# A node pass followed by an edge layer: the edge layer's matrices, row gathers and boundary sums issued one step earlier, and the key comparisons spread over more steps

## The chip, the cores and the metric

One core of one Trainium2 chip runs the whole program. The metric is device time in microseconds (us) of one execution; lower is better. TensorE is called PE below, VectorE DVE, ScalarE ACT, GpSimd POOL and SyncE, which issues most transfers, SP. A line of the kernel is written L320.

## The reference

There are 10000 nodes with 512 features and 2500 edges (src, dst), sorted by dst. Four graph layers follow one another, each with a residual sum and a layer norm. Cut to what matters here:

```
x = norm(x + L0(x))    # sage: h = relu(mean over in-edges of x[src] @ W1l + b1 + x @ W1r); the same once more on h
x = norm(x + L1(x))    # ten steps of a weighted diffusion over the edges
x = norm(x + L2(x))    # graph attention over the edges, then norm, a narrow feed-forward, norm
x = norm(x + L3(x))    # equivariant convolution over the edges, gates, linear maps
```

Only nodes that an edge touches need the edge terms. A node without edges goes through the four layers with its own row alone.

## The kernel before

**Two parts.** The node pass computes all 10000 rows as if they had no edges. Then four edge layers (L0 to L3 in the code) compute the rows of the 2500 edges' nodes and put them in the output. Rows lie in tiles of 125, four tiles to a group of 500: 20 groups of nodes (NG), 20 tiles of edges (ET) in five groups (EG).

**The node pass is a pipeline of five stages.** Stage A (first layer) works on group s in step s, B on group s - 1, L on s - 2, C on s - 3, S on s - 4. So there are 24 steps, 0 to 23; steps 20 to 23 have no A any more and drain the pipeline. Steps 0 to 5 and 14 to 23 are written out, steps 6 to 13 are a loop of two steps a turn (`node_steps`). Each engine has its own function (`pe_step`, `act_step`, `dve_step`, `pool_step`, and `step` in the SP block), in which the order is written by hand; semaphores count what is done. In a step PE runs, in order: two tiles of the hidden layer (`a_p1`, L304), the feed-forward sums of stage L (`b_f`, L334 and L337), two more hidden tiles (`a_p2`, L304), transposes (`b_t`, L296), gates (`c_g1`, L311), transposes (`a_t`), L360, `c_g2`, the four tiles of the second matmul (`a_o1`, `a_o2`, L320), transposes of stage L's rows (`c_x`) and the output maps (`c_o`, L414 and L417). The results go through two rings of four PSUM banks; ring "t" is emptied by ACT (mostly L501 and L509), ring "r" by DVE (L629 for `a_o1` and `a_o2`, L665 for `b_f`, L640 and L643 for `c_o`). L650 and L656 on DVE are the squares of stage C, L615 and L633 are norm statistics, L622 prepares the root that ACT takes (L541 and others). POOL adds a bias to the input rows of the next group (L751, four tiles) and prepares three terms of stages B and L (L758, L760, L764). The last DVE copy-out of an output group, L640, waits until the store of the group before (L270, L271) has landed, since both use the one block O.

**Beside the node pass the edges are sorted.** In steps 0 to 5 the kernel counts, for both key arrays (q = 0 is dst, q = 1 is src), how many keys are smaller and equal. A histogram is made by one-hot matmuls in step 0, DVE turns it into a table (`dve_key_table`), SP stores the table, and POOL looks up all 40 tiles in it by indirect DMA (`pool_look_up`, L491), eight in each of steps 1 to 5, at the end of its step. DVE counts equal keys inside a tile (`dve_own_tiles`, a cast and 20 instructions of L458 per key array) and in all tiles before it (`dve_compare`, L465; the tile number t gives its width, t x 125). COUNTED says in which step and at which of two places which tiles are compared. In step 14 records are built from it (`dve_records`) and scattered in steps 14 to 17; in step 18 they are back.

**The table's path in step 0.** PE makes the histogram, `a_t`, `a_o1`, then a small matmul (L434), and waits for the semaphore value BEFORE, which DVE gives when it has copied the small matmul's result (L480). Between the running sums (L474) and that copy DVE runs `dve_own_tiles(1)`.

**The start of the first edge layer is in the drain.** Three things are prepared there. ACT makes 20 diagonal matrices (L515) at the start of step 21 (BUILD0), PE spreads them (`pe_build`, L1197, five matmuls into ring banks) and DVE compares them into the selection matrices S and M (`dve_build`, L1169 to L1179). In step 22 (ENDS0) DVE makes the boundary weights (`dve_boundary_weights`), PE sums the rows at tile boundaries (`pe_boundaries`, L925, 40 matmuls) from gathered rows of x, and DVE copies them out (`dve_b_evac`); PE's `c_o` waits for that. SP copies them next to the gathered rows in step 23 (`sp_ext`). POOL gathers the 20 tiles of x rows (L1047) after its last node work. Then `pe_L0` works through its jobs: rows of segments (L935) through ACT (L963) into the matmul L955. All of it shares one block of SBUF, the arena, whose parts are named by offsets (`at(offset, shape)`); the edge layer's buffers lie on node buffers that are done.

Of the kernel before, what the change touches and what calls it, by code (L numbers as in the profile page):

```python
# [5 lines left out]
P = 125  # L6
TG = 4
# [38 lines left out]
def gnn_kernel(nc, x, x_cols, cols, rows, b1_row, wsmall, w32, w_ffn, w_left, ident_in, w_r1, w_r2, w_l1, w_l2, w_q, w_k, w_v, w_o,  # L46
               keys, key_cols, rec_in, earlier_in, digits_in, later_in, mask_in, abs_in, out):
    ctx = ExitStack()
    with ctx:
# [96 lines left out]
        def grows(dram, g):  # L146
# [19 lines left out]
        LOOP_START, LOOP_END = 6, NG - 6  # L166
        COUNTED = {(1, 0): (0, 1, 14), (1, 1): (0, 14, ET), (2, 1): (1, 1, 14), (3, 1): (1, 14, 16), (4, 1): (1, 16, 18),
                   (5, 1): (1, 18, ET)}
# [87 lines left out]
        def sp_second_loads(sp):  # L256
            sp.dma_start(rowv[:, R_LN1G:R_END, :], rows[R_LN1G:R_END].partition_broadcast(128)).then_inc(s_rows, 16)
            sp.dma_start(ws[:, :], wsmall).then_inc(s_w2, 16)
            sp_rows(sp, 1, 1)
            sp.wait_ge(counts, TABLE)  # L260
            sp.dma_start(key_table.rearrange("(h l) q -> h l q", l=LO), tab).then_inc(key_dma, 16)
# [12 lines left out]
        def pe_step(pe, c, st_, s, par):  # L274
# [121 lines left out]
            if isinstance(s, int) and s == ENDS0:  # L396
                pe.wait_ge(NR_sb, st_.count("c_o"))
                pe.wait_ge(bn0, 1)
                pe_boundaries(pe, c, Bd[:, :], lambda t: V0[:, t, :], D, lambda g: e0_x[g].full(16 * TG))
# [53 lines left out]
        def dve_own_tiles(dve, q):  # L453
            dve.wait_ge((keys_in, key_dma)[q], 16)
            nc.vector.tensor_copy(keys_f[q], keys_f[q].bitcast(I32)).then_inc(counts, 1)
            for t in range(ET):
                dve.wait_ge(counts, OWN[q] + t + 1)
                nc.vector.scalar_tensor_tensor(junk_v[:, 0:P], keys_f[q][:, t * P:(t + 1) * P], key_of(own_key, q, t),  # L458
                                               ones[:, :], ALU.is_equal, ALU.mult,
                                               accum_out=in_own[:, q, t:t + 1]).then_inc(counts, 1)  # L460

        def dve_compare(dve, q, lo, hi):
            for t in range(lo, hi):
                dve.wait_ge(counts, TABLE + (ET - 1) * q + t - 1)
# [3 lines left out]
        def dve_key_table(dve):  # L468
# [9 lines left out]
            dve_own_tiles(dve, 1)  # L478
# [8 lines left out]
        def pool_look_up(pool, lo, hi):  # L487
            pool.wait_ge(key_dma, 32)
# [7 lines left out]
        def act_step(act, st_, s, par):  # L496
# [15 lines left out]
            if isinstance(s, int) and s == BUILD0:  # L512
                act.wait_ge(rec_done, 2)
                for t in range(ET):
                    i = nc.scalar.activation(diag0(t // TG)[:, t % TG, :], ident[0:P, 0:P], ACT.Identity,  # L515
                                             scale=RD[:, t, Q_DST:Q_DST + 1])
                i.then_inc(s_end, 1)
# [32 lines left out]
            if has(s, "A"):  # L550
                if later(s):
                    act.wait_ge(A["z"], 4 * s)
                for k in range(KC):
                    evac("a_t", k, hT[:, k, :], func=ACT.Relu, bias=col(C_L0B1 + k))
            if has(s, "B"):
# [42 lines left out]
        def dve_step(dve, c, st_, s, par):  # L598
# [77 lines left out]
            if has(s, "L"):  # L676
# [13 lines left out]
                if isinstance(s, int) and s == LAG["L"] + 1:  # L690
                    dve.wait_ge(key_dma, 32)
# [54 lines left out]
        def pool_step(pool, st_, s, par):  # L746
# [5 lines left out]
            if has(s, "B"):  # L752
                if later(nB):
# [25 lines left out]
        hist_in, hist_ps, key_dma, looked_up = (sem(k) for k in "digits_in histogram second_keys_in_then_table_put counts_in".split())  # L779
        DIGITS, ONEHOT, OWN = 2, 2, (4, 4 + (ET + 1) + 4)  # L780
        HIST = OWN[0] + ET + 1
        RUNNING = HIST + 2
        BEFORE = OWN[1] + ET + 2
        TABLE = BEFORE + 1
        COMPARED = TABLE + 2 * (ET - 1)
# [282 lines left out]
        BUILD0, ENDS0 = NG + 1, NG + 2  # L1068

        def diag0(g):  # L1070

            return at(14336 + GR * g if g < 4 else 26624, [TG, P], P)
# [144 lines left out]
        ZZ0 = at(16384, [ET, D], P)  # L1217
        PR0 = [at(26624 + G4 * k if k < 3 else 14336, [TG, D], P) for k in range(4)]
        FT0 = [at(32768 + 2000 * k, [KC, GR]) for k in range(2)]
        BF0, b1row = at(37800, [D], NB), at(37280, [D], P)  # L1220
# [38 lines left out]
        def sp_L0(sp, c):  # L1259
# [9 lines left out]
            for g in range(EG):  # L1269
# [11 lines left out]
                store(sp, X2d, E, g, PR0[1], x2_put)  # L1281
# [58 lines left out]

        def pool_L0(pool, c):
# [14 lines left out]
            for t in range(ET):  # L1356
                gather(V0[:, t, :], x, idd[:, 1, t:t + 1], e0_x[t // TG])
            pool.wait_ge(C["xg"], 3 * NG)
            parts(0)
            pool.wait_ge(C["o"], 4 * NG)  # L1360
            for g in range(1, 4):
                parts(g)
# [80 lines left out]
        def dve_L0(dve, c):  # L1443
# [11 lines left out]
            for kind, g in JOBS0:  # L1455
# [19 lines left out]
                else:  # L1475
# [11 lines left out]
                    dve_two_norms(dve, c, Zg, PR0[0], PR0[1])  # L1487
# [39 lines left out]
        def pool_L1(pool, c):  # L1527
# [9 lines left out]
            for g in range(EG):  # L1537
                sources(g)
# [1296 lines left out]
        def _(sp):  # L2835
# [7 lines left out]
            for q, done in enumerate((keys_in, key_dma)):  # L2843
# [4 lines left out]
            def step(st_, s, par):  # L2848
# [10 lines left out]
                if isinstance(s, int) and s == ENDS0:  # L2859
                    sp.wait_ge(bn0, 1)  # L2860
                    sp_segment_ends(sp, Sx, Sd)
# [11 lines left out]
                if isinstance(s, int) and s == NG:  # L2873
# [36 lines left out]
        def _(dve):  # L2910
# [10 lines left out]
            dve_key_table(dve)  # L2921

# [22 lines left out]
        def _(pool):  # L2945
            pool.wait_ge(b_in, 16)

            def step(st_, s, par):
# [11 lines left out]
            pool.wait_ge(A["t"], 4 * NG)  # L2960
            pool.wait_ge(A["p_put"], 32 * NG)
            pool.wait_ge(A["z_put"], 32 * NG)
            pool.wait_ge(rec_done, 2)
# [78 lines left out]
```

## Time and profile before

| | us |
|---|---|
| three runs | 2792.57, 2794.45, 2796.85 |
| median | 2794.45 |
| profiled execution | 2790.6 |
| its span, first to last instruction | 2788.8 |
| PE busy | 2287.9 (82%) |
| DVE busy | 1795.4 (64%) |
| ACT busy | 1008.8 (36%) |
| POOL busy | 1134.5 (41%) |
| mean granted PE clock | 0.900 |

The profile is of one execution. Times in it count from its first instruction. PE's busy share is time with a matmul in flight, which says nothing of how full the array is. A busy engine bounds nothing by itself: the chain of waits, followed back from the last instruction, tells which work the end hung on. In a timeline row the bracket holds the idle time of the engine before the instruction and what ended it. "x4" says that four like instructions were merged.

### The profile page before, as it was taken

How to read it: one execution, taken by the hardware profiler on the slowest of the kernel's cores; microseconds unless marked ns; L12 is line 12 of the kernel's file. 1: busy time of each engine (PE TensorE's matmuls, PEld its weight loads, DVE VectorE, ACT ScalarE, POOL GpSimd, SP SyncE). 2: the span in 40 equal slices, each digit the busy share in tenths (PEclk: the TensorE clock that was granted, in tenths of full speed). 3: DMA queues.
4: the chain of work that ended last, by engine and by line, in shares of the span. 5: the costliest groups of instructions: out<-in, count | busy, mean ns of one | idle time of the engine just before them, and what ended most of it. 6: DMA issues, size and time to landing. Idle time of an engine off the chain costs nothing.

```text
span 2788.8 us, 29062 instructions
## 1 busy us (share of the span) xinstructions
PE 2287.9 (82%) x9582; PEld 1194.7 (43%) x9582; DVE 1795.4 (64%) x3856; ACT 1008.8 (36%) x1735; POOL 1134.5 (41%) x869
## 2 busy tenths in 40 slices
PE   7989999999999669997076767539999798388786
PEld 3445555555555435543031212114444554154465
DVE  7989878788878661345853343453657758648753
ACT  1345555554454531220432222231111132266553
POOL 1857463545684544400734655631220201133222
PEclk9999999999999889998578888869999698599898
DMA  6343533343433246415745556571220302222221
GB/s 218 96 117 100 141 104 118 103 119 109 117 109 104 78 118 159 131 54 177 221 116 151 140 148 171 140 213 30 57 62 19 83 2 60 75 74 80 57 57 53
DMA packets 214541, 298.54 MB, mean 107 GB/s; under 512 B 100006, under 2 KB 100501, under 8 KB 213018
## 3 DMA queue, kind: packets, MB, share of 16 engines
q1 hardware_dynamic: 108186, 213.98, 25.6%
q0 software_dynamic: 106240, 83.12, 12.1%
q8 instruction: 62, 1.02, 0.2%
q14 instruction: 53, 0.43, 0.0%
HBM read 171.66 MB, written 160.65 MB: 119 GB/s over the span
## 4 chain that ended last, share of the span: by engine, by line
PE 58%; DVE 17%; issue 7%; POOL 7%; DMA 6%; ACT 5%; SPq 0%; POOLq 0%; DVEq 0%; ACTq 0%
PE bank L320 9%; PE bank L1957 8%; PE bank L304 7%; PE bank L955 7%; POOL arena L1550 4%; PE bank L2553 3%; PE bank L296 3%; PE bank L935 2%; PE bank L311 2%; DMA arena<-y_table,ids 2%; POOL arena L1047 2%; PE bank L312 2%; PE bank L2436 2%; PE bank L417 2%; DVE lst L993 2%
## 5 line engine op out<-in xcount | busy, mean ns | idle before, releaser
L1047 POOL DMA_INDIRECT arena<-x_table,idd x120 | 151.2, 1260 | 640.7 <-DVE arena L2223 155.1
L1550 POOL DMA_INDIRECT arena<-y_table,ids x180 | 229.8, 1277 | 159.1 <-DMA y_table<-arena 107.0
L1957 PE MATMUL bank<-arena 128*125 128x512 f32 x640 | 292.6, 612 | 1.5 <-ACT arena L963 0.8
L304 PE MATMUL bank<-arena 128*125 128x512 f32 x640 | 284.5, 598 | 8.7 <-DMA ident<-ident_in 8.7
L1604 PE MATMUL bank<-arena 125*125 125x512 f32 x360 | 208.6, 709 | 100.5 <-DMA arena<-y_table,ids 96.2
L320 PE MATMUL bank<-arena 128*125 128x512 f32 x640 | 280.8, 596 | 10.2 <-DVE arena L480 8.4
L1778 DVE SCALAR_TENSOR_TENSOR arena<-arena,v,bank 125x512 f32<-125x512 f32 x180 | 134.3, 746 | 194.0 <-PE bank L1604 186.3
L758 POOL TENSOR_TENSOR arena<-arena,rowv 125x512 f32<-125x512 f32 x80 | 99.5, 1279 | 355.4 <-DVE arena L686 256.7
L963 ACT ACTIVATE arena<-bank 128x500 f32<-128x500 f32 (+1 forms) x210 | 114.5, 591 | 290.8 <-PE bank L935 144.7
L955 PE MATMUL bank<-arena 128*125 128x512 f32 x480 | 208.7, 592 | 0.0
L1655 ACT ACTIVATE bank<-arena 125x512 f32<-125x512 f32 x180 | 107.5, 600 | 272.1 <-DVE arena L1778 267.1
L320 PEld LDWEIGHTS bank<-arena 128*125 128x125 f32 x640 | 120.5, 189 | 164.0 <-issue 151.6
L1957 PEld LDWEIGHTS bank<-arena 128*125 128x125 f32 x640 | 120.7, 194 | 154.5 <-issue 151.4
L304 PEld LDWEIGHTS bank<-arena 128*125 128x125 f32 x640 | 117.9, 189 | 160.6 <-issue 154.3
L1604 PEld LDWEIGHTS bank<-arena 125*125 125x125 f32 x360 | 68.6, 214 | 240.8 <-issue 174.3
L501 ACT ACTIVATE arena<-bank,colv 128x500 f32<-128x500 f32 x220 | 139.4, 715 | 34.3 <-PE bank L312 31.8
L615 DVE BATCH_NORM_STATS2 st<-arena 125x6 f32<-125x512 f32 x240 | 148.2, 680 | 2.7
L907 PE MATMUL bank<-ident,arena 125*128 125x125 f32 x640 | 82.4, 285 | 74.5 <-DMA arena<-x_table,idd 70.6
L760 POOL TENSOR_SCALAR arena<-arena,q 125x512 f32<-125x512 f32 x80 | 140.3, 1767 | 0.0
L969 ACT ACTIVATE lsr<-lsr 125x4 f32<-125x4 f32 (+1 forms) x55 | 11.3, 205 | 348.4 <-DVE lsr L1002 316.6
L955 PEld LDWEIGHTS bank<-arena 128*125 128x125 f32 x480 | 88.9, 188 | 110.4 <-issue 110.1
L296 PEld LDWEIGHTS bank<-ident,arena 125*128 125x128 f32 x960 | 111.0, 157 | 45.0 <-issue 34.0
(402 smaller groups left out, 4397.0 us busy)
## 6 DMA issues: line engine op xcount, KB each, us to landing
y_table<-arena SPq DMA_DIRECT2D x36, 896.0 KB
p_table<-arena SPq DMA_DIRECT2D x25, 896.0 KB
z_table<-arena SPq DMA_DIRECT2D x25, 896.0 KB
x_table<-arena SPq DMA_DIRECT2D x25, 896.0 KB
arena<-x_cols SPq DMA_DIRECT2D x20, 1000.0 KB, 6.4
arena<-x SPq DMA_DIRECT2D x20, 896.0 KB
out<-arena SPq DMA_DIRECT2D x20, 896.0 KB
x_by_src<-arena SPq DMA_DIRECT2D x5, 896.0 KB
```

Of the source, the lines that this page charges most:

```text
L296: i = nc.tensor.transpose(b[:, j * P:(j + 1) * P], src, ident[0:P, 0:P])
L304: i = nc.tensor.matmul(b[0:P, :], xT[:, k, j * P:(j + 1) * P], W1r[:, k, :], start=k == 0, stop=k == KC - 1)
L320: i = nc.tensor.matmul(b[0:P, :], hT[:, k, j * P:(j + 1) * P], W2r[:, k, :], start=k == 0, stop=k == KC - 1)
L501: nc.scalar.activation(dst, st_.bank(part, i)[0:parts, 0:GR], func, **kw).then_inc(NT_sb, 1)
L615: nc.vector.bn_stats(st[:, q, j, :], src[:, j, :]).then_inc(S[bn], 1)
L760: nc.gpsimd.tensor_scalar(T[1 - par][:, j, :], T[1 - par][:, j, :], q2[1 - par][:, j:j + 1], None, ALU.mult).then_inc(B["wq"], 1)
L955: i = nc.tensor.matmul(b[0:P, 0:n], fT[:, k, j * P:(j + 1) * P], W[:, k, :], start=q * KC + k == 0, stop=q * KC + k == last)
L1047: nc.gpsimd.indirect_dma_start(out=dst, out_offset=None, in_=table, in_offset=bass.IndirectOffsetOnAxis(ap=idx, axis=0), bounds_check=limi ...
L1550: nc.gpsimd.indirect_dma_start(out=V1[0:P, t, :], out_offset=None, in_=Yd[i % 2], in_offset=bass.IndirectOffsetOnAxis(ap=ids[:, 2, t:t + 1 ...
L1604: nc.tensor.matmul(bank[t % RING1][0:P, :], Ss[:, t, :], V1[:, t, :], start=False, stop=True, skip_group_check=True).then_inc(P_sum, 1)
L1778: nc.vector.scalar_tensor_tensor(Y[:, t, :], before[:, t, :], RR[:, t:t + 1], bank[t % RING1][0:P, :], ALU.mult, ALU.add).then_inc(P_out, 1)
L1957: i = nc.tensor.matmul(b[0:P, :], fT[:, k, j * P:(j + 1) * P], W[:, k, :], start=k == 0, stop=k == KC - 1)
```

## The change

It has four parts. (1) `dve_own_tiles(1)` moves from inside `dve_key_table` to behind it, with semaphores of its own for the second key array and for the table. (2) COUNTED spreads the comparisons of the second key array over steps 2 to 7 (tiles 1 to 7, 8 to 10, 11 to 13, 14 and 15, 16 and 17, 18 and 19) where it had them in steps 2 to 5 (1 to 13, 14 and 15, 16 and 17, 18 and 19); POOL looks up six tiles a step in steps 1 to 7. The loop begins at step 8. (3) The diagonal matrices move to step 19 behind `a_t`, the build to step 20, the boundary weights and sums to step 21, the copy beside the rows to step 22; twelve x gathers are issued in step 20 before POOL's stage B work. (4) The buffers of the first edge layer get other places in the arena, W1l is loaded after the build, and the waits of the p gathers follow the new places.

```diff
-        LOOP_START, LOOP_END = 6, NG - 6
-        COUNTED = {(1, 0): (0, 1, 14), (1, 1): (0, 14, ET), (2, 1): (1, 1, 14), (3, 1): (1, 14, 16), (4, 1): (1, 16, 18),
-                   (5, 1): (1, 18, ET)}
+        LOOP_START, LOOP_END = 8, NG - 6
+        COUNTED = {(1, 0): (0, 1, 14), (1, 1): (0, 14, ET), (2, 1): (1, 1, 8), (3, 1): (1, 8, 11), (4, 1): (1, 11, 14),
+                   (5, 1): (1, 14, 16), (6, 1): (1, 16, 18), (7, 1): (1, 18, ET)}
...
             if isinstance(s, int) and s == ENDS0:
-                pe.wait_ge(NR_sb, st_.count("c_o"))
+                pe.wait_ge(NR_sb, st_.count("b_f", 4))
                 pe.wait_ge(bn0, 1)
...
         def dve_own_tiles(dve, q):
-            dve.wait_ge((keys_in, key_dma)[q], 16)
+            dve.wait_ge((keys_in, keys2_in)[q], 16)
...
                 nc.vector.tensor_copy(tab[:, :, 2 * q + 1], hist[:, q, :])
-            dve_own_tiles(dve, 1)
             dve.wait_ge(hist_ps, 3)
...
         def pool_look_up(pool, lo, hi):
-            pool.wait_ge(key_dma, 32)
+            pool.wait_ge(tab_put, 16)
...
-            if isinstance(s, int) and s == BUILD0:
-                act.wait_ge(rec_done, 2)
-                for t in range(ET):
-                    i = nc.scalar.activation(diag0(t // TG)[:, t % TG, :], ident[0:P, 0:P], ACT.Identity,
-                                             scale=RD[:, t, Q_DST:Q_DST + 1])
-                i.then_inc(s_end, 1)
             if has(s, "B"):
...
                     evac("a_t", k, hT[:, k, :], func=ACT.Relu, bias=col(C_L0B1 + k))
+            if isinstance(s, int) and s == BUILD0 - 1:
+                act.wait_ge(rec_done, 2)
+                for t in range(ET):
+                    i = nc.scalar.activation(diag0(t // TG)[:, t % TG, :], ident[0:P, 0:P], ACT.Identity,
+                                             scale=RD[:, t, Q_DST:Q_DST + 1])
+                i.then_inc(s_end, 1)
...
             if has(s, "B"):
+                if isinstance(s, int) and s == NG:
+                    pool.wait_ge(A["t"], 4 * NG)
+                    pool.wait_ge(A["p_put"], 32 * NG)
+                    pool.wait_ge(A["z_put"], 32 * NG)
+                    pool.wait_ge(rec_done, 2)
+                    pool_first_rows(pool, 0, 12)
                 if later(nB):
                     pool.wait_ge(B["z3"], 4 * nB)
...
-        BUILD0, ENDS0 = NG + 1, NG + 2
+        BUILD0, ENDS0 = NG, NG + 1
...
-            return at(14336 + GR * g if g < 4 else 26624, [TG, P], P)
+            return at(GR * g if g < 4 else 34249, [TG, P], P)
...
-        ZZ0 = at(16384, [ET, D], P)
-        PR0 = [at(26624 + G4 * k if k < 3 else 14336, [TG, D], P) for k in range(4)]
-        FT0 = [at(32768 + 2000 * k, [KC, GR]) for k in range(2)]
-        BF0, b1row = at(37800, [D], NB), at(37280, [D], P)
+        ZZ0 = at(22528, [ET, D], P)
+        PR0 = [at(16384 + G4 * k if k < 3 else 14336, [TG, D], P) for k in range(4)]
+        FT0 = [at(o, [KC, GR]) for o in (34249, 36400)]
+        BF0, b1row = rowv[0:NB, R_L3, :], at(32768, [D], P)
...
+        def pool_first_rows(pool, lo, hi):
+            for t in range(lo, hi):
+                gather(V0[:, t, :], x, idd[:, 1, t:t + 1], e0_x[t // TG])
...
-            for t in range(ET):
-                gather(V0[:, t, :], x, idd[:, 1, t:t + 1], e0_x[t // TG])
-            pool.wait_ge(C["xg"], 3 * NG)
+            pool_first_rows(pool, 12, ET)
+            pool.wait_ge(B["z3"], 4 * NG)
             parts(0)
-            pool.wait_ge(C["o"], 4 * NG)
-            for g in range(1, 4):
-                parts(g)
+            parts(1)
+            pool.wait_ge(C["o"], 4 * NG - 4)
+            parts(2)
+            parts(3)
             pool.wait_ge(C["out"], 32 * NG)
...
             for g in range(EG):
+                if g == 1:
+                    pool.wait_ge(x2_put, 32 * EG)
                 sources(g)
...
-                if isinstance(s, int) and s == ENDS0:
-                    sp.wait_ge(bn0, 1)
-                    sp_segment_ends(sp, Sx, Sd)
...
-                if isinstance(s, int) and s == NG:
+                if isinstance(s, int) and s == BUILD0:
+                    sp.wait_ge(R_sb, EG)
+                    sp_segment_ends(sp, Sx, Sd)
                     sp.dma_start(W1l, w_l1).then_inc(w0_in, 16)
...
             dve_key_table(dve)
+            dve_own_tiles(dve, 1)
...
-                    if 1 <= s <= 5:
-                        pool_look_up(pool, 8 * s - 8, 8 * s)
+                    if 1 <= s <= 7:
+                        pool_look_up(pool, 6 * s - 6, min(6 * s, 2 * ET))
```

## Rows read from the trace of the kernel before

**Rows 1.** The page of the profile: its first line.

```profile
span 2788.8 us, 29062 instructions
```

**Rows 2.** Chain that ended last, in order of time: start us, us, what.

```profile
164.43 13.73 PE bank L320 x32
...
212.57 13.73 PE bank L320 x32
...
259.12 13.73 PE bank L320 x32
```

**Rows 3.** Timeline of PE, first 170 us: start us, us, line, op, tiles [idle before <-releaser].

```profile
36.60 0.24 PE L434 MATMUL bank<-arena 79*79 79x2 f32 x2
45.23 9.38 PE L320 MATMUL bank<-arena 128*125 128x512 f32 x16 [8.39 <-DVE arena L480]
...
96.12 1.14 PE L334 MATMUL bank<-arena 32*125 32x512 f32 x8
...
98.05 7.13 PE L304 MATMUL bank<-arena 128*125 128x512 f32 x16
...
126.50 7.03 PE L304 MATMUL bank<-arena 128*125 128x512 f32 x16
```

**Rows 4.** Timeline of DVE, first 170 us.

```profile
26.20 1.24 DVE L458 SCALAR_TENSOR_TENSOR Bd<-Sd,kfc,ones 125x125 uint8<-125x125 f32 x1
...
36.71 0.35 DVE L458 SCALAR_TENSOR_TENSOR Bd<-Md,kfc,ones 125x125 uint8<-125x125 f32 x1
...
90.30 1.26 DVE L629 TENSOR_TENSOR arena<-arena,bank 125x512 f32<-125x512 f32 x2
...
121.94 1.25 DVE L465 TENSOR_SCALAR_CACHE_REDUCE Bd<-Md,kfc 125x1000 uint8<-125x1000 f32 x1
...
131.56 1.28 DVE L629 TENSOR_TENSOR arena<-arena,bank 125x512 f32<-125x512 f32 x2
```

**Rows 5.** Timeline of POOL: four-tile sums (L751) and look-ups (L491).

```profile
43.69 5.08 POOL L751 TENSOR_TENSOR arena<-arena,rowv 125x512 f32<-125x512 f32 x4 [12.58 <-DMA arena<-x]
...
187.87 4.92 POOL L751 TENSOR_TENSOR arena<-arena,rowv 125x512 f32<-125x512 f32 x4
...
226.50 1.32 POOL L491 DMA_INDIRECT found<-key_table,kci  x1 [0.19 <-issue]
...
239.35 4.93 POOL L751 TENSOR_TENSOR arena<-arena,rowv 125x512 f32<-125x512 f32 x4
```

**Rows 6.** Timeline of DVE in steps 4 and 5.

```profile
185.96 7.38 DVE L650 TENSOR_TENSOR arena<-arena 128x500 f32<-128x500 f32 x3
...
234.13 1.85 DVE L650 TENSOR_TENSOR arena<-arena 128x500 f32<-128x500 f32 x3
...
240.25 4.07 DVE L622 TENSOR_SCALAR sr<-mv 125x4 f32<-125x4 f32 x1
```

**Rows 7.** Timeline of PE in steady state, step 9.

```profile
423.97 7.13 PE L304 MATMUL bank<-arena 128*125 128x512 f32 x16
...
440.58 8.75 PE L320 MATMUL bank<-arena 128*125 128x512 f32 x20
```

**Rows 8.** Timelines of ACT, DVE and PE in the drain (steps 20 to 23).

```profile
964.81 5.89 ACT L515 ACTIVATE arena<-ident,RD 125x125 f32<-125x125 f32 x20
...
965.70 0.69 DVE L640 SCALAR_TENSOR_TENSOR arena<-arena,bank 125x384 f32<-125x384 f32 x1 [8.02 <-PE bank L417]
...
1019.65 8.78 PE L925 MATMUL bank<-arena,Bd 125*40 125x512 f32 x40
...
1032.73 0.69 DVE L640 SCALAR_TENSOR_TENSOR arena<-arena,bank 125x384 f32<-125x384 f32 x1 [2.84 <-DMA out<-arena]
```

**Rows 9.** Chain that ended last, in order of time: two stores.

```profile
1023.72 8.98 DMA out<-arena
...
1311.12 5.91 DMA x_table<-arena
```

**Rows 10.** Busy time in one stretch: PE, PEld, DVE, ACT, POOL (x instructions), clock, DMA.

```profile
994.20:1001.10 6.90, 5.45 (x22) 3.31 (x23) 6.80 (x22) 4.42 (x8) 2.57 (x3) 0.75 0.90 263
```

More of the change, by code:

```diff
@@ L260, in sp_second_loads @@
             sp.wait_ge(counts, TABLE)
-            sp.dma_start(key_table.rearrange("(h l) q -> h l q", l=LO), tab).then_inc(key_dma, 16)
+            sp.dma_start(key_table.rearrange("(h l) q -> h l q", l=LO), tab).then_inc(tab_put, 16)
             for dst, src in ((wleft, w_left), (w2x4[:, 0, :], w_ffn[:, 0:D])):
@@ L463, in dve_compare @@
             for t in range(lo, hi):
-                dve.wait_ge(counts, TABLE + (ET - 1) * q + t - 1)
+                dve.wait_ge(counts, EARLIER + (ET - 1) * q + t - 1)
                 nc.vector.tensor_scalar(junk_v[:, 0:t * P], keys_f[q][:, 0:t * P], key_of(own_key, q, t), None,
@@ L690, in dve_step @@
                 if isinstance(s, int) and s == LAG["L"] + 1:
-                    dve.wait_ge(key_dma, 32)
+                    dve.wait_ge(tab_put, 16)
                 dve.wait_ge(B["z3"], 4 * nL + 4)
@@ L778, in gnn_kernel @@
         counts = sem("counts")
-        hist_in, hist_ps, key_dma, looked_up = (sem(k) for k in "digits_in histogram second_keys_in_then_table_put counts_in".split())
-        DIGITS, ONEHOT, OWN = 2, 2, (4, 4 + (ET + 1) + 4)
+        hist_in, hist_ps, tab_put, keys2_in, looked_up = (sem(k) for k in
+            "digits_in histogram table_put second_keys_in counts_in".split())
+        DIGITS, ONEHOT, OWN = 2, 2, (4, 4 + (ET + 1) + 6)
         HIST = OWN[0] + ET + 1
         RUNNING = HIST + 2
-        BEFORE = OWN[1] + ET + 2
+        BEFORE = RUNNING + 3
         TABLE = BEFORE + 1
-        COMPARED = TABLE + 2 * (ET - 1)
+        EARLIER = OWN[1] + ET + 1
+        COMPARED = EARLIER + 2 * (ET - 1)
         kfc, kci = sb("kfc", [P, 2 * ET]), sb("kci", [P, 2 * ET], I32)
@@ L1280, in sp_L0 @@
                     sp.wait_ge(x2_put, 32 * g)
-                store(sp, X2d, E, g, PR0[1], x2_put)
+                store(sp, X2d, E, g, PR0[2], x2_put)
             c.r = R0 + TG * len(JOBS0)
@@ L1486, in dve_L0 @@
                         dve.wait_ge(x2_put, 32 * g)
-                    dve_two_norms(dve, c, Zg, PR0[0], PR0[1])
+                    dve_two_norms(dve, c, Zg, PR0[0], PR0[2])
         Ss = at(0, [ET, P], P)
@@ L2842, in _ @@
             sp.dma_start(W2r[:], w_r2).then_inc(s_wo, 16)
-            for q, done in enumerate((keys_in, key_dma)):
+            for q, done in enumerate((keys_in, keys2_in)):
                 sp.dma_start(keys_all[q].bitcast(I32), keys[q].partition_broadcast(128)).then_inc(done, 16)
@@ L2959, in _ @@
             c.r = EG
[L2960 to L2963, printed above, removed]
             pool_L0(pool, c)
```

## The prediction

> **What bounds the kernel now.** I read the page first for the span [rows 1], then the chain of waits, because the title of the change names two places in it. From step 5 on the chain is PE: the second matmuls of the node pass (L320) begin at 259.12 in step 5 and at 440.58 in step 9 [rows 2, 7], 181.5 us for four steps, 45.4 us each, with PE never idle. Before that the steps are longer: step 3 to 4 takes 48.1 us, step 4 to 5 takes 46.5 [rows 2]. There and in steps 0 to 2 the chain runs through DVE. PE stands 8.39 us in step 0 for DVE's table [rows 3], and in step 2 DVE holds the banks with key comparisons until 131.56 [rows 4]. In the drain (steps 20 to 23) PE is mostly idle, and what ends last is neither the matrices nor the boundary sums but the last two output blocks: the copy-out at L640 waits for a store of 8.98 us [rows 8, 9]. After the drain PE bounds the first edge layer again. The profiled execution took 2790.6 us for a span of 2788.8, 3.9 us under the 2794.45 median of the runs shown; I sum against it and carry the difference to the median.
>
> **Part 1: the table goes ahead of the second key array's tile work.** PE's small matmul (L434) ends at 36.84; DVE would copy its result at 37.0 instead of 45.03, so PE's last two tiles of step 0 run from about 37.2 [rows 3]. They also keep their pace: 7.0 us rather than 9.38, and end at 44.2 instead of 54.6. DVE's 21 instructions are only moved: a cast of 1.45 us and 20 tiles of 0.39 us (0.35 and a read of the accumulator [rows 4]), from 37.6 on. POOL's additions at 43.69 [rows 5] run into them; during the like burst one tile takes 1.24 us [rows 4], so four tiles stretch and DVE is free at 50.4, and through step 0's tiles (8 instructions of 0.6) at 55.2 instead of 56.6. What follows on DVE in step 1, 13 and 6 comparisons of the first key array, is as before. So DVE moves up only 1.4 us. PE's next wait is for the four output banks: L334 starts when DVE has emptied the last of them, at 91.5 in the profile [rows 4], 90.2 now, and not at 96.12 behind the hidden matmuls [rows 3]. L304 behind it ends at 99.2 instead of 105.2, and with it the ACT copies and the square root, which DVE waits for: 6.0 us gained where DVE reaches the comparisons of step 2, at 110.5.
>
> **Part 2: comparisons spread.** A comparison against t tiles takes 0.24 + 0.13 t us (1.25 and a read of 0.08 for 8 [rows 4]). Step 2 keeps tiles 1 to 7 (5.4 us) and loses 8 to 13, from 121.94 to 131.6 [rows 4]: 9.7 us. DVE begins its tile sums at 115.9, PE's second tiles end at 119.1 and DVE is done at 121.3, 15.2 us earlier. PE then enters step 3 at 120.9 instead of 126.50 [rows 3] and finds its banks empty; its three waits there (11 us with those for ACT, and matmuls at the lower clock behind them) go. From the end of the hidden matmuls to L320 the steady state has 9.6 us (431.0 to 440.58) [rows 7]. So L320 of step 3 starts at 120.9 + 15.7 + 9.7 = 146.3 instead of 164.43 [rows 2]: **18.1 us**. The lower bound is 11.5 us: that last stretch takes 16.2 us in the profile's step 3, where the clock was down.
>
> Steps 3 to 7 now carry comparisons (4.3, 5.0, 4.0, 4.5, 5.0 us by the same prices) and six look-ups each, where steps 3 to 5 had eight. The comparisons lie under DVE's waits for PE in its tile sums, as in step 5, which takes 45.4 us with 5.2 us of them. The look-ups cost through POOL's next additions. Eight look-ups and their gaps take 12.85 us, and the additions after them start 13.2 us after PE's second matmuls end [rows 5]. They stretch whatever DVE has with two operands in SBUF: L650 takes 7.38 us instead of 1.85, and L622 4.07 instead of 0.2 [rows 6]. With six look-ups the burst lies 3.2 us earlier, 10.0 to 15.0 us after PE, on the second of DVE's two L656 additions (they end 11.2 us after it when nothing disturbs). DVE stalls 4.1 us there, then owes 2.5 us of statistics that in step 5 ran under the burst; it reaches L665 at 18.4 us, against 18.1 in the profile's step 5. I therefore price each of steps 3 to 7 like step 4 to 5, at 46.5 us. Five of them are 232.5 us; the profile has 48.1 + 46.5 + 3 x 45.4 = 230.8. **1.7 us is given back**, 16.4 left at step 8. Bounds: 45.4 each (3.8 us gained), 48.1 each (9.7 us lost).
>
> A rule of the Trainium skill bears on this, on the page SBUF — State Buffer, section Who interferes with whom: a VectorE instruction with two SBUF inputs and a GpSimd instruction that reads SBUF exclude each other for one whole instruction. The rows agree that there is exclusion, but L650 lost 5.5 us to a burst of four instructions, not 1.2 to one. By the rule each stall would be about one POOL addition and the five steps would fall back to 45.4; that is the third rival.
>
> **Part 3: the drain.** Each moved piece, against what ends there:
> - ACT's 20 diagonal matrices, 5.89 us [rows 8], go into step 19 behind the hidden layer's copies. ACT has a 5 us wait before its last copies there, so they fit with 0.3 us to spare. Zero, at most 1 us.
> - DVE's build (6.9 us, of which DVE is busy 6.80 [rows 10]) falls in step 20 into DVE's 8.02 us wait for PE [rows 8]. PE's c_o now waits for it, to 964.3, which is when it started anyway. In step 21 6.8 us leave DVE, and the boundary weights (2.1 us) come in, on the path to the root of the next norm; ACT's root comes 2.2 us later than DVE's value, so it absorbs them.
> - Twelve row gathers (18.2 us) enter POOL's queue in step 20 ahead of the additions for step 21, in a wait of 27 us; they delay those by 2 to 4 us, due 16 us later. SP's wait for the build holds only a store due much later. The gathers of the other eight end near 981.
> - The boundary sums, 8.78 us of PE [rows 8], go to step 21, where PE stands between c_g2 and c_x. They end at 997.5, c_x can't start before 998.7, c_o starts 0.4 us earlier than now. In step 22 they held c_o from 1022 to 1030, but L640 waited for the output store until 1032.73 anyway [rows 8]. So they free nothing beyond 0.4 us.
> - That store ran at 8.98 us with the p gathers beside it [rows 9]. These are now issued before 1019 and landed by 1025. An undisturbed store of this size took 5.91 us [rows 9]. I take **3.1 us** for it (bounds 0 and 3.1), 3.5 with the 0.4.
> - Relaid buffers, the table's own semaphore, the loop two steps shorter: no time. The X2 block moved under layer 1's rows makes POOL wait for a store issued some 20 us before; covered.
>
> **The sum.** 16.4 + 3.5 = 19.9 us; I round down to 19 for the two slacks under half a microsecond. Profiled 2771.6, median **2775.5 us**. The next bounds are PE in steps 3 to 19 and the last output store in the drain. Likeliest case: 2770 to 2780, chance 0.46.
>
> **Rivals.**
> - Every step from 3 to 7 costs 48.1 us, because the burst lands on L650 as in step 4. For it: six look-ups put it 2 us behind L650's start [rows 5, 6]. Then 18.1 - 9.7 + 3.5 = 11.9 us: 2782.5, chance 0.20.
> - The drain opens: the store isn't the end, and 8.78 us of boundary sums and 1.5 of waits leave the path in place of 3.5. Then 26.7 us: 2767.8. Against it is the wait at L640. Chance 0.05.
> - Bursts cost no more than one instruction, steps of 45.4: 18.1 + 3.8 + 3.5 = 25.4: 2769, chance 0.14.
> - The change doesn't do what it says: the low clock stays in step 3 (11.5 us), bursts cost 2.7 us each (9.7 lost), the store is as slow. 1.8 us: 2792.6, chance 0.10. A difference within 0.2% (5.6 us) is about what a measurement of this kernel can't tell from none.
> - Slower: POOL's bursts in steps 3 to 7 stall DVE for their full 5.5 us with nothing to absorb it, 50.9 us a step, 23.7 us over the profile's 230.8, against a start gain of 11.5. Then 12.2 us slower: 2806.6, chance 0.05. It is slower by over 5.6 us once a burst costs over 4.2 us a step with that start. Against it: in the profile such stalls cost 2.7 and 1.1.
>
> **The numbers.** Faster: 0.46 + 0.20 + 0.05 + 0.14 = 0.85. Same 0.10, slower 0.05. The range takes in the bounds of the look-up price and of the store, and the first three rivals: 2767 to 2788.
>
> **What would show it.** Right: L320 of step 0 without the 8.39 us wait; L320 of step 3 near 146, of step 8 near 379 instead of 395.3; DVE's L656 or L650 stretched to some 6 us in steps 3 to 7; L925 in step 21; L640 in step 22 still released by the output store, near 1029 less the shift. Wrong: steps 3 to 7 at 48 us or more; PE idle in step 21 before L925 for the x gathers; c_x of step 19 or 21 waiting longer for ACT; a gain in the drain of over 5 us.

## The result and the profile after

The changed kernel takes 2787.56 us (median of 20 runs), the kernel before 2795.09 (20 runs). The ratio, which leaves out one run of the changed kernel that took 4097.81 us at a granted clock of 0.549, is 0.9977, 95% interval 0.9966 to 0.9987: 6.4 us faster, between 3.6 and 9.5. The forecast was 19 us faster.

| | before | after |
|---|---|---|
| profiled execution, us | 2790.6 | 2787.4 |
| span, us | 2788.8 | 2785.6 |
| PE busy, us | 2287.9 | 2300.4 |
| mean granted PE clock | 0.900 | 0.894 |

The two profiled executions lie 3.2 us apart. I read the second one in the order of the forecast. First PE's timeline of the changed kernel: start us, us, line, operation, what ended the idle time before it.

```profile
37.45 7.13 PE L320 MATMUL bank<-arena 128*125 128x512 f32 x16 [0.25 <-DVE arena L479]
...
88.90 1.14 PE L334 MATMUL bank<-arena 32*125 32x512 f32 x8 [1.07 <-DVE arena L628]
...
145.84 13.90 PE L320 MATMUL bank<-arena 128*125 128x512 f32 x32
...
195.62 13.90 PE L320 MATMUL bank<-arena 128*125 128x512 f32 x32
...
243.61 13.90 PE L320 MATMUL bank<-arena 128*125 128x512 f32 x32
...
339.79 13.90 PE L320 MATMUL bank<-arena 128*125 128x512 f32 x32
...
387.94 13.90 PE L320 MATMUL bank<-arena 128*125 128x512 f32 x32
...
433.33 13.90 PE L320 MATMUL bank<-arena 128*125 128x512 f32 x32
```

The wait of 8.39 us for DVE's table [rows 3] is 0.25 us now, and L320 of step 3 starts at 145.84 (164.27 before; the forecast said 146.3). So 18.4 us are gained at step 3. At step 8 only 7.2 are left: 387.94 against 395.17. Steps 3 to 7 took 49.8, 48.0 and three times 48.1 us (a step is counted from one start of L320 to the next); from step 8 on it is 45.4 again. DVE's timeline shows what holds them, POOL's shows why.

```profile
167.56 7.32 DVE L649 TENSOR_TENSOR arena<-arena 128x500 f32<-128x500 f32 x3
...
188.03 2.73 DVE L685 SCALAR_TENSOR_TENSOR arena<-arena,rs 125x512 f32<-125x512 f32 x4
...
216.73 6.04 DVE L742 TENSOR_TENSOR arena<-arena 125x512 f32<-125x512 f32 x1
...
265.31 7.32 DVE L649 TENSOR_TENSOR arena<-arena 128x500 f32<-128x500 f32 x3
...
313.40 7.32 DVE L649 TENSOR_TENSOR arena<-arena 128x500 f32<-128x500 f32 x3
...
363.32 6.86 DVE L655 TENSOR_TENSOR arena<-arena 128x500 f32<-128x500 f32 x2
```

```profile
167.90 1.48 POOL L490 DMA_INDIRECT found<-key_table,kci  x1 [0.30 <-issue]
169.41 4.92 POOL L750 TENSOR_TENSOR arena<-arena,rowv 125x512 f32<-125x512 f32 x4
190.84 4.97 POOL L763 TENSOR_TENSOR arena<-arena,rowv 125x512 f32<-125x512 f32 x4 [16.51 <-DVE arena L685]
...
217.29 4.92 POOL L750 TENSOR_TENSOR arena<-arena,rowv 125x512 f32<-125x512 f32 x4
```

L649 is the square that was L650 before [rows 6]. L655 (L656 before) adds these squares up, and L742 is the last addition on the output block, just ahead of them. In every one of these five steps one of the three is stretched by POOL's four additions (L750), which stand behind six look-ups (L490). The stall feeds itself: DVE comes late to L685, POOL's next work waits for L685 (16.51 us idle), the look-ups and the additions follow, and meet one of the three again. In all five steps L763 starts 0.1 to 0.3 us behind the end of L685, also where the profile names PE as its releaser. The round takes about as long as a step: from the additions at 169.41 it is 21.4 us to the end of L685 (190.76), 17.0 for L763 to L769 (to 207.81) and 9.5 for the look-ups, so the next additions come at 217.29, 47.9 us later.

The step of 49.8 us has something on top: PE's gate matmuls (`c_g1`, L311 and L312) ran in part at the lower clock level there. This is their stretch on the way from step 3 to 4, and from step 5 to 6 (its length; busy PE, PEld, DVE, ACT, POOL; clock as a share of 2.4 GHz; DMA share; GB/s):

```profile
185.93:191.22 5.29, 5.29 (x10) 2.30 (x11) 5.19 (x9) 3.79 (x5) 0.38 (x1) 0.68 0.68 245
...
283.68:287.27 3.59, 3.59 (x10) 1.70 (x11) 3.59 (x7) 3.41 (x5) 0.00 (x0) 1.00 0.95 339
```

They took 5.29 us instead of 3.59, which is the 1.7 us between 49.8 and 48.1.

In the drain the forecast's marks are there. The chain of the changed kernel:

```profile
1014.99 4.81 DMA out<-arena
...
1027.62 2.93 ACT arena L565 x4
...
1031.07 3.84 PE bank L942 x32
1034.90 13.74 PE bank L962 x32
```

The store takes 4.81 us and not 8.98 [rows 9], and it is still what DVE's last copy-out waits for:

```profile
1019.82 0.66 DVE L639 SCALAR_TENSOR_TENSOR arena<-arena,bank 125x384 f32<-125x384 f32 x1 [6.16 <-DMA out<-arena]
```

The first edge layer's rows (L962, L955 before) start at 1034.74 by PE's timeline, against 1050.49: 15.8 us earlier. But the span is only 3.2 us shorter, so 12.6 us went elsewhere behind this point. Where, and why the start gained more in the profile than the runs show, the experiments tell.

### The profile page after: what moved, and what is told of

Same layout as the page of the kernel before. It is cut to its first block, busy times and chain, and to the rows that moved or that the text cites. A ratio compares the mean times of both kernels' runs of the same rounds, so it can differ in the third digit from the quotient of the medians.

```text
span 2785.6 us, 28859 instructions
## 1 busy us (share of the span) xinstructions
PE 2300.4 (83%) x9582; PEld 1199.2 (43%) x9582; DVE 1806.8 (65%) x3856; ACT 1008.3 (36%) x1735; POOL 1132.7 (41%) x869
## 4 chain that ended last, share of the span: by engine, by line
PE 56%; DVE 20%; issue 6%; DMA 6%; POOL 5%; ACT 5%; SPq 1%; POOLq 0%; DVEq 0%; ACTq 0%
PE bank L1970 9%; PE bank L320 8%; PE bank L962 7%; PE bank L304 6%; POOL arena L1563 3%; PE bank L2566 3%; PE bank L296 3%; PE bank L942 2%; DMA arena<-y_table,ids 2%; DVE st L614 2%; PE bank L1617 2%; POOL arena L1054 2%; PE bank L311 2%; PE bank L2449 2%; PE bank L312 2%
## 5 line engine op out<-in xcount | busy, mean ns | idle before, releaser
L320 PE MATMUL bank<-arena 128*125 128x512 f32 x640 | 278.5, 593 | 2.1 <-ACT arena L500 1.8
L763 POOL TENSOR_TENSOR arena<-arena,rowv 125x512 f32<-125x512 f32 x80 | 99.3, 1273 | 318.3 <-DVE arena L685 175.0
L962 PE MATMUL bank<-arena 128*125 128x512 f32 x480 | 208.7, 593 | 0.0
L320 PEld LDWEIGHTS bank<-arena 128*125 128x125 f32 x640 | 119.8, 188 | 154.3 <-issue 150.5
L765 POOL TENSOR_SCALAR arena<-arena,q 125x512 f32<-125x512 f32 x80 | 140.0, 1761 | 0.0
L962 PEld LDWEIGHTS bank<-arena 128*125 128x125 f32 x480 | 88.9, 188 | 110.4 <-issue 110.1
```

The source lines that it names most:

```text
L320: i = nc.tensor.matmul(b[0:P, :], hT[:, k, j * P:(j + 1) * P], W2r[:, k, :], start=k == 0, stop=k == KC - 1)
L765: nc.gpsimd.tensor_scalar(T[1 - par][:, j, :], T[1 - par][:, j, :], q2[1 - par][:, j:j + 1], None, ALU.mult).then_inc(B["wq"], 1)
L962: i = nc.tensor.matmul(b[0:P, 0:n], fT[:, k, j * P:(j + 1) * P], W[:, k, :], start=q * KC + k == 0, stop=q * KC + k == last)
```

## The experiments

Theory 1: the look-ups ahead of POOL's additions eat what the start gains. Its rival: the comparisons spread over steps 3 to 7 do. Theory 2: what is lost behind the drain is scatter between executions. Its rival: the relaid buffers or the new wait of layer 1 cost it. Nine more kernels ran, and three repeats of the two kernels. Marks of each profiled execution, from PE's timeline (starts of L320 in steps 3, 8 and 19; start of the first edge layer's rows) and the span, in us:

| execution | step 3 | step 8 | step 19 | rows | step 19 to rows | rows to end |
|---|---|---|---|---|---|---|
| before | 164.3 | 395.2 | 908.5 | 1050.5 | 142.0 | 1738.3 |
| before_again1 | 161.8 | 390.0 | 903.7 | 1044.6 | 140.8 | 1748.7 |
| before_again2 | 162.7 | 390.9 | 902.7 | 1044.1 | 141.4 | 1741.4 |
| after | 145.8 | 387.9 | 899.5 | 1034.7 | 135.2 | 1750.9 |
| changed_again | 146.3 | 389.9 | 901.7 | 1040.1 | 138.4 | 1748.2 |
| start_only | 146.1 | 388.2 | 899.8 | 1041.2 | 141.4 | 1755.2 |
| drain_only | 161.5 | 389.7 | 903.4 | 1038.2 | 134.8 | 1751.6 |
| look_behind | 146.4 | 373.7 | 887.3 | 1022.1 | 134.8 | 1743.9 |
| eight_lookups | 156.1 | 384.8 | 896.7 | 1032.0 | 135.3 | 1757.7 |
| old_comparisons | 158.1 | 399.2 | 912.7 | 1050.3 | 137.6 | 1741.1 |
| both_behind | 145.7 | 373.0 | 884.9 | 1021.7 | 136.9 | 1739.7 |
| drain_look_behind | 155.0 | 382.1 | 895.7 | 1032.7 | 137.0 | 1746.7 |
| gathers_late | 145.3 | 389.1 | 903.9 | 1050.8 | 146.9 | 1743.6 |
| sums_late | 146.3 | 389.8 | 901.6 | 1043.8 | 142.3 | 1758.9 |

### The two halves alone: start_only and drain_only

start_only is the kernel before with the diff's hunks on the table order, the semaphores, COUNTED, the loop's start and the look-ups; drain_only has all the others.

> The changed start alone (the table ahead of the second array's tile sums, comparisons and look-ups spread to step 7), drain and first edge layer as in the kernel before. Where the start is all that parts the two kernels up to step 18: L320 of step 3 at 146, of step 8 at 388, and the rows of the first edge layer at 1050.7 - 7.3 = 1043. Two theories on what comes after them (in the changed kernel 1750.7 us from those rows to the end of the span, before 1738.1): if this is mere scatter of the granted clock in the later layers, this kernel too ends anywhere between 1735 and 1752 us after them; if the relaid buffers or the new wait of layer 1 cost it, this kernel has 1738. Time 2788 by the second, 2788 to 2795 by the first.

Measured: 2794.34 us (12 runs) against 2793.53, ratio 0.9995, interval 0.9972 to 1.0018, no difference that can be told. Step 8 comes at 388.2 as expected, the rows at 1041.2 (1043 expected). From the rows to the end it took 1755.2 us with no buffer moved, more than the changed kernel (1750.9) and more than the 1752 that mere scatter was given. That speaks against the rival of theory 2.

> The changed drain and relaid buffers alone, the start as in the kernel before. L320 of step 8 at 395.3 as before. By the recorded prediction the drain gives 3.5 us: rows of the first edge layer at 1047.2. By the changed kernel's trace, which gains 15.8 there with 7.3 of it from the start, it gives 8.5: rows at 1042.2. Then 1738 us to the end if later layers only scatter (time near 2786 to 2791), 1750 if the relaid buffers cost 12 us later (time 2799).

Measured: 2791.21 us (12 runs), ratio 0.9983, interval 0.9963 to 1.0003. Step 19 to the rows takes 134.8 us instead of 142.0, so the drain gives 7.2 here. The surprise is its start, which is that of the kernel before and yet reaches step 8 at 389.7 and not at 395.3. So the rows come at 1038.2 and not at 1042.2. A mark of a single execution is no base to subtract from.

### Look-ups behind the additions: look_behind

```diff
                 for j in range(TG):
                     nc.gpsimd.tensor_tensor(Z[par][:, j, :], Z[par][:, j, :], row(R_L0B2), ALU.add).then_inc(A["xb"], 1)
+                if isinstance(s, int) and 2 <= s <= 7:
+                    pool_look_up(pool, 7 * s - 14, min(7 * s - 7, 2 * ET))
...
-                    if 1 <= s <= 7:
-                        pool_look_up(pool, 6 * s - 6, min(6 * s, 2 * ET))
```

> The changed kernel with the look-ups put behind POOL's four additions of the step (L750) instead of ahead of them, seven each in steps 2 to 7. Theory 1, the additions delayed by look-ups cost steps 3 to 7 their 2.7 us each: now 45.4 each, L320 of step 3 near 146, of step 8 at 373, no DVE addition over 2 us there, rows of the first edge layer near 1020. Rival, the comparisons that now lie in steps 3 to 7 hold DVE: steps stay at 48.1, L320 of step 8 near 388. Time by theory 1 about 13 to 15 us under the changed kernel: 2773; by the rival 2787.

Measured: 2772.32 us (6 runs) against 2793.53, ratio 0.9928, interval 0.9899 to 0.9956: 20 us faster than before. L320 of step 8 starts at 373.7, every step from 3 to 13 takes 45.4 or 45.5, though steps 3 to 7 hold the same comparisons. POOL's timeline in this kernel:

```profile
160.26 4.95 POOL L750 TENSOR_TENSOR arena<-arena,rowv 125x512 f32<-125x512 f32 x4
...
188.77 4.96 POOL L765 TENSOR_TENSOR arena<-arena,rowv 125x512 f32<-125x512 f32 x4 [12.12 <-PE bank L296]
```

The additions come right behind L320's matmuls, where DVE reads PSUM and only the small L713 is held (2.38 us); the squares have their 1.85 us again. POOL still waits for DVE: L685 ends at 188.67, 0.1 us ahead of L765, and the PE transposes that the profile names ended at 184.02. But now the additions follow at once behind POOL's three terms, and the look-ups fall into POOL's idle time. Theory 1 holds, its rival falls.

### The same from three other sides: eight_lookups, old_comparisons, drain_look_behind

```diff
-                    if 1 <= s <= 7:
-                        pool_look_up(pool, 6 * s - 6, min(6 * s, 2 * ET))
+                    if 1 <= s <= 5:
+                        pool_look_up(pool, 8 * s - 8, 8 * s)
```

> The changed kernel with eight look-ups each in steps 1 to 5 as before, the comparisons spread as in the change. Theory 1, where POOL's additions fall in DVE's work decides: eight look-ups put them 3 us later, past the gathers' sums, so step 3 to 4 costs 48.1 at most, 4 to 5 46.5, the rest 45.4, and L320 of step 8 starts at 146 + 48.1 + 46.5 + 3 x 45.4 = 377. Rival, the comparisons hold DVE: 388. Time 2776 by theory 1, 2787 by the rival.

Measured: 2782.58 us (10 runs), ratio 0.9950, interval 0.9928 to 0.9971. From step 3 to step 8 it takes 228.7 us, against 242.1 in the changed kernel, with the same comparisons: again the look-ups decide. The time lies between the two that were expected and does not tell them apart; the steps do. Step 8 starts at 384.8 and not at 377, because the collisions moved ahead of L320 of step 3, which starts at 156.1: L713, on the way to the root of step 1, takes 5.68 us, and L621 takes 5.01. DVE's timeline:

```profile
92.04 5.68 DVE L713 TENSOR_SCALAR dd<-mv 125x4 f32<-125x4 f32 x1
...
140.38 5.01 DVE L621 TENSOR_SCALAR sr<-mv 125x4 f32<-125x4 f32 x1
```

old_comparisons puts the old COUNTED into the changed kernel.

```diff
-        COUNTED = {..., (2, 1): (1, 1, 8), (3, 1): (1, 8, 11), (4, 1): (1, 11, 14),
-                   (5, 1): (1, 14, 16), (6, 1): (1, 16, 18), (7, 1): (1, 18, ET)}
+        COUNTED = {..., (2, 1): (1, 1, 14), (3, 1): (1, 14, 16), (4, 1): (1, 16, 18), (5, 1): (1, 18, ET)}
```

> The changed kernel with the comparisons spread as before (1 to 13 of the first array in step 2, the rest in steps 3 to 5); the table order and the six look-ups a step stay. By the recorded prediction the six comparisons back in step 2 cost 9.7 us: L320 of step 3 near 155.5 instead of 145.8. For the steps after it: if POOL's delayed additions are the cause, the steps 3 to 7 still cost 46 to 48 us each; if it is the comparisons, those of step 7 and 6 (which have none now) fall to 45.4.

Measured: 2793.18 us (one run). L320 of step 3 at 158.1, 12.2 us later than in the changed kernel (9.7 expected). Steps 3 to 7 take 47.0, 48.2, 48.2, 48.1 and 49.7 us. Steps 6 and 7 have no comparison and pay in full; in step 7 the gate matmuls ran at the lower clock too (5.31 us).

> The changed drain on the old start (table order, comparisons, loop), with the look-ups behind POOL's additions, ten each in steps 2 to 5. If the look-ups ahead of the additions are what costs from step 3 on, each step from 3 takes 45.4 here too, and the old start is 15 to 16 us behind look_behind at L320 of step 3 (162 against 146.4) and still 15 to 16 at step 8 (389 against 373.7). If instead the old start loses its surplus on the way in some other manner, step 8 comes before 385. Time: look_behind's 2772 plus 15: 2787.

Measured: 2781.22 us (7 runs), ratio 0.9950, interval 0.9926 to 0.9973. Steps of 45.5 and 45.4 from step 3, as expected, but step 3 starts at 155.0 and not at 162, and step 8 at 382.1, so the old start had lost part of its delay on the way, as the second case says. In the old start the additions hit the sums of squares ahead of step 3 as well. DVE's timeline of before_again1:

```profile
138.51 6.92 DVE L656 TENSOR_TENSOR arena<-arena 128x500 f32<-128x500 f32 x2
```

Without it, step 2 takes 45.6 us and not 52.4 (1.7 of the 6.8 are gate matmuls at the lower clock, 5.29 us instead of 3.59). So of the 16.6 us between the two starts at step 3, the table order and the comparisons make 8.6 (155.0 against 146.4, both with the look-ups behind the additions). Most of the other 8.0 is one collision, which the changed start does not meet before step 3 and then meets five times.

### The repeats: before_again1, before_again2, changed_again

> The kernel before once more, for its profile alone. Theory: its profiled execution was an unlucky one at the start (POOL's additions of step 1, released by the load of x at 43.7, fell on DVE's table work and cost 2.5 us, and step 3 to 4 took 48.1) and a lucky one behind the drain. Then a typical execution has L320 of step 8 near 390 instead of 395.2, the rows of the first edge layer near 1045 instead of 1050.7, and more than 1738 us from there to the end. Rival: the start is the same each time (395, 1050.7), and what was gained by the change was lost again later through the change.

> The kernel before a third time, with the same expectation: L320 of step 8 either near 390 or near 395, the rows at that plus 655.3, and then between 1738 and 1758 us to the end.

> The changed kernel once more, for its profile. Its start hardly hangs on when x lands (DVE's table work is done by 45): L320 of step 8 at 388 to 390, step 19 to the rows 135.2 us, rows at 1034.7 to 1037, and then between 1738 and 1758 us to the end.

Measured: 2795.07, 2787.28 and 2790.09 us, one run each. The old start reaches step 8 at 390.0 and 390.9, the changed one at 389.9, all as expected. The rows of changed_again come at 1040.1, later than the 1037 expected: it needed 138.4 us from step 19 and not 135.2. The execution profiled first took 53.4 us for step 2 and 48.1 for step 3, where the repeats take 52.1 to 52.4 and 45.5. It also had DVE's table work (L483) under POOL's additions, 2.53 us instead of 0.70 in drain_only, but so had before_again2 (2.71), so that is not what sets it apart. Its end was short as well: the last stage, from the first 11.90 us group of L2553 on, takes 335.7 us in it and 338 to 345 in the 13 others. The change touches nothing there. The first edge layer takes 247.4 us in all 14 executions, from its rows to its first store, relaid or not. The diffusion layer, from its first group L1577 (L1590 after) to the first L1957 of the next, takes 478 to 493, whatever the kernel. Of the 12.6 us, 1.8 fall ahead of the attention layer, 3.8 in it and 6.9 in the last stage. From the rows to the end the four executions with the old buffers take 1745.9 us on average and the ten with the new ones 1748.2, each between 1738 and 1759. So scatter accounts for the 12.6, as theory 2 says; a loss of two or three us in the later layers is not excluded.

### The pieces of the drain: sums_late, gathers_late

```diff
-        BUILD0, ENDS0 = NG, NG + 1
+        BUILD0, ENDS0 = NG, NG + 2
...
-                pe.wait_ge(NR_sb, st_.count("b_f", 4))
+                pe.wait_ge(NR_sb, st_.count("c_o"))
```

> The changed kernel with the boundary sums (8.78 us of PE) back in step 22, everything else moved as in the change. By the recorded prediction their move frees nothing beyond 0.4 us. By the changed kernel's trace, where the store is done at 1019.8 and these sums would run from 1011 to 1020 ahead of the c_o matmuls (1013.7 now), the last copy-out comes 3 to 4 us later: from L320 of step 19 to the rows of the first edge layer 138.5 to 139.5 us instead of 135.2, and 2.8 more (141 to 142) if it is their place in PE's stream that brings the low clock onto the transposes ahead of the rows (6.62 us before, 3.84 now).

Measured: 142.3 us from step 19 to the rows, so all that the drain had gained is gone (one run, 2804.46 us). ACT's last copies of the output block come 132.5 us after step 19, against 128.1 in the changed kernel: these 4.4 us are the sums'. The other 2.6 are the lower clock on L942 (6.42 us), which four of the eight drains with early sums met too; that the place of the sums brings it is not shown. PE's and DVE's timelines:

```profile
1013.62 8.78 PE L932 MATMUL bank<-arena,Bd 125*40 125x512 f32 x40
1023.91 0.70 PE L414 MATMUL bank<-arena 128*125 128x128 f32 x4 [1.51 <-DVE rowv L995]
...
1037.56 6.42 PE L942 MATMUL bank<-Sd,arena 127*128 127x125 f32 x32 [4.17 <-ACT arena L970]
```

```profile
1025.38 0.69 DVE L639 SCALAR_TENSOR_TENSOR arena<-arena,bank 125x384 f32<-125x384 f32 x1 [1.52 <-PE bank L417]
```

L639 waits for PE and no longer for the store. So in the kernel before the sums were a second wait just under the store's. The change shortens the one and takes away the other, and with the sums back the quick store is worth nothing.

gathers_late issues all 20 gathers behind the additions of step 20.

```diff
-                    pool_first_rows(pool, 0, 12)
...
-            pool_first_rows(pool, 12, ET)
+            pool_first_rows(pool, 0, ET)
```

> The changed kernel with all 20 row gathers behind POOL's additions of step 20, as before, and the boundary sums still in step 21. Theory 1: the twelve early gathers are what lets the sums stand in step 21 and the p gathers end ahead of the output store. Without them the last gather of x rows is issued near 987, the sums end 1 to 3 us later and hold the c_x behind them, the p gathers meet the store (6 to 9 us instead of 4.8), and the rows of the first edge layer come 2 to 6 us later against step 19 (135.2 us in the changed kernel). Rival: POOL has time enough without it, 135.2 again.

Measured: 146.9 us, 11.7 more than in the changed kernel where 2 to 6 were expected (one run, 2796.15 us). PE's timeline:

```profile
992.53 1.92 PE L930 MATMUL bank<-arena,Bd 125*40 125x512 f32 x8 [0.63 <-DMA arena<-x,idd]
1000.51 3.64 PE L930 MATMUL bank<-arena,Bd 125*40 125x512 f32 x8 [6.06 <-DMA arena<-x,idd]
```

The last group of sums waits 6.06 us for its rows, and all of `c_x` behind it. The sums over segments (L940 here) met the lower clock as well, 5.46 us instead of 3.84. The store stays short here too (4.80 us), so this expectation was wrong in its second half. The early gathers serve the sums.

### The faster version: both_behind

look_behind, and the record writes behind the additions as well.

```diff
-        RECORDS = {LOOP_END + k: (10 * k, 10 * k + 10) for k in range(4)}
+        RECORDS = {LOOP_END + 1 + k: (14 * k, min(14 * k + 14, 2 * ET)) for k in range(3)}
...
+                if isinstance(s, int) and s in RECORDS:
+                    pool_records(pool, *RECORDS[s])
```

> The look-ups behind POOL's additions as in look_behind, and the 40 writes of the boundary records as well (14, 14 and 12 in steps 15 to 17 behind the additions instead of ten ahead of them in the steps after 14). In the changed kernel the additions of steps 15 to 18 start 36 us late and stretch DVE's small instruction (L621) to 4.8 and 3.3 us; step 14 to 15 takes 54.0 and 15 to 16 45.7. Theory: with the additions in time these fall to near 49 and 45.5, 3 to 5 us in all, so L320 of step 18 starts 3 to 5 us earlier against step 14 (190.7 us in the changed kernel), and the time is that much under look_behind (2772): 2768. Rival: DVE's own 10 us of record arithmetic in step 14 is what costs there, and nothing changes.

Measured: 2769.73 us (7 runs) against 2796.79, ratio 0.9921, interval 0.9892 to 0.9950. Step 14 to 18 takes 189.5 us, against 191.1 in look_behind and 190.7 in the changed kernel. That is 1.2 to 1.6 us, under the 3 to 5 expected: step 14 still takes 53.1, although no L621 is stretched any more (4.77 us in look_behind, 0.17 here). This fits the rival, DVE's own record arithmetic, but no kernel changed that alone. Against look_behind the time cannot be told apart.

## Why the prediction was wrong

**The start, right in size.** The 8.39 us wait is gone and L320 of step 3 is at 145.84, against 146.3 forecast. The old start stands at 161.5 to 164.3 in four executions (mean 162.6), the changed one at 145.3 to 146.3 in five (mean 146.0). So 16.6 us are gained there; the forecast's 18.1 had subtracted from the worst of the four. That the size came out is in part luck: the forecast names the table and the comparisons as causes, and they make 8.6 of it (drain_look_behind against look_behind). Most of the rest is the collision of POOL's additions with L656 (6.94 us), which it does not name.

**Steps 3 to 7, the step that failed.** "I therefore price each of steps 3 to 7 like step 4 to 5, at 46.5 us ... 1.7 us is given back." They took 242.1 us, not 232.5. Over the same executions the old start needs 228.9 us on average from step 3 to 8 and the changed one 243.0: 14.1 of the 16.6 us are given back, 2.5 are left at step 8. The first rival (48.1 each) had the mechanism. On top of it comes the lower clock in the gate matmuls behind the stall: 1.7 us in each step of 49.8, of which the five executions have eight, 2.7 us on average. The forecast was wrong in two ways. It put the burst, POOL's four additions, 10.0 us after PE behind six look-ups, on the second L656 (L655 now), for 4.1 us; it comes at 169.41, 9.7 us after the end of L320 (145.84 and 13.90), on the last of the three L649, and stretches them from 1.85 to 7.32 us. And it took the stall as an offset inside the step, counted from PE, when POOL's next work waits for L685, the very DVE work that the stall delays. Its own rows had the sign: behind the same eight look-ups the additions came 9.7 us after PE's end in step 3 and 13.0 in step 4 [rows 2, 5]. With eight, the round from 187.87 to 239.35 takes 51.5 us, more than a step, so the additions move back out of the squares (9.7, 13.0 and 17.1 us after PE in steps 3 to 5 of the kernel before). With six it takes about as long as the stalled step, and nothing moves the two apart while look-ups last.

**The rule on exclusion.** A stalled DVE instruction waits for the whole burst of four POOL instructions: L649 lost 5.5 us, as in [rows 6], not 1.2. The page SBUF — State Buffer of the Trainium skill, section Who interferes with whom, says that whoever issues first has the shared ports for the whole instruction. The third rival read this as one POOL addition, and the measurement decides against that reading. L622, which the forecast counts among the instructions with two operands in SBUF, reads only one block (`mv`) and was stretched all the same.

**The drain, right in size and half right in cause.** From step 19 to ACT's last copies of the output block (L565 and L566 of step 23) the four executions with the old drain take 130.7 to 132.1 us (mean 131.4), the eight with the whole new one 127.7 to 128.4 (mean 128.1): 3.3 us, against 3.5 forecast. "So they free nothing beyond 0.4 us" holds only while the store is the last wait; sums_late, at 132.5 us, shows that its 3.1 us needed the sums gone as well. The forecast had named a gain of over 5 us in the drain as a sign of being wrong, and it was 5.2 on average to the start of the rows. What the forecast lacked are PE's sums over segments right behind (L935, L942), the first work of the edge layer's rows. They took 6.62 to 6.83 us in the old drain, where the granted clock stood at the lower level of 1.2 GHz, and 3.84 in four of the eight, 5.3 to 6.8 in the others (mean 4.9): 1.8 us more.

The stretch of these sums in the kernel before:

```profile
1045.00:1050.00 5.00, 5.00 (x26) 5.00 (x25) 0.00 (x0) 2.02 (x4) 4.09 (x4) 0.51 0.98 260
```

The same in the changed kernel:

```profile
1030.00:1035.00 5.00, 3.93 (x33) 3.87 (x34) 0.00 (x0) 4.14 (x9) 0.00 (x0) 1.00 0.68 202
```

The clock is 0.51 in the one and 1.00 in the other. In the changed kernel the dip falls on the 32 segment sums before these, 5.43 us (clock 0.69) instead of 3.81, with nothing waiting for them.

**The sum.** 2.5 us at step 8, 0.8 in steps 8 to 19 (513.1 against 512.3 over the same nine executions) and 5.2 in the drain (141.4 against 136.2 on average) make 8.5. The runs say 6.4, with an interval of 3.6 to 9.5. The other parts that the forecast priced at nothing did cost nothing: ACT's matrices hold `c_x` for 0.25 us, and the first edge layer keeps its 247.4 us. The last rival, that the kernel gets slower, needed 4.2 us a step over 45.4; it was 3.2 (243.0 less 227.0, over five steps).

**Open.** Why the execution of before profiled first ended 3 to 9 us quicker in its last stage is not settled, nor what decides in which drain the segment sums, and in which steps the gate matmuls, meet the lower clock. None of the kernels tried either.

## What to carry to other kernels

When small transfers are queued on an engine ahead of a burst that can hold another engine, ask where the burst lands, and put the transfers behind it: the same 40 look-ups, moved over four instructions, were worth more than the change itself (14 us by the two ratios, 15 at step 8, against 6.4). A gain at one point of a pipeline is worth what is left of it where the steady state begins, and a stall that delays its own cause repeats in every step. Before an effect of a few us is worked out from one profiled execution, compare its marks with those of a second one: here the kernel before scattered by 5 us at step 8 and by 10 behind the drain.

## What the runs showed of the hardware

A DVE instruction on 125x4 elements is held as long as a large one: L621, 0.17 us when undisturbed, took 5.01 us under POOL's additions in eight_lookups (they last 4.94). L713 took 5.68: it began 0.73 us ahead of the additions, when POOL was still in a look-up, and ended with them. L628, which reads PSUM, ran beside the same additions in look_behind at its usual 0.69 us.
